# A rarely taken path of TensorE as a loop over pairs of groups, more unread products, and two weight splits placed later

### What is the reference?

```python
x = L0_attn_x                                                # 8 x 256 x 256, float32
x = x + 0.5 * _L0_ffn_ref(_layernorm(x), router_w, w1, v1, w2)   # 64 experts, top 8, capacity 32
x = x + _L0_attn_ref(_layernorm(x), Wq, bq, Wk, bk, Wv, bv, Wo, bo)  # 16 heads of 128, 4 key/value heads
x = x + 0.5 * _L0_ffn_ref(_layernorm(x), router_w, w1, v1, w2)
```

```python
pos = jnp.arange(R) - starts[e_s]
valid = pos < C
xg = jnp.zeros((E, C, D), x.dtype).at[e_s, pos_c].add(jnp.where(valid[:, None], x[tok_s], 0.0))
h = jax.nn.silu(jnp.einsum('ecd,efd->ecf', xg, w1)) * jnp.einsum('ecd,efd->ecf', xg, v1)
y = jnp.einsum('ecf,efd->ecd', h, w2)
```

### What was edited?

TensorE's general path is written as one body for a pair of groups, the first pair ahead of a loop and the others in it: 32 matmuls stand in the program in place of 128. The unread products before the test go from 14 to 18. VectorE makes the low parts of weight pieces 1 and 2 after it has normalised the first four tiles, not before the test; ScalarE makes the high part of piece 4 after its copies of the summed tokens, with piece 5.

```diff
@@ ScalarE @@
             expert_layer(0)
-            for n in range(2, 5):
+            for n in range(2, 4):
                 split_high(n)
             act.wait_ge(small_loaded, 64)
...
-            split_high(5)
+            for n in range(4, 6):
+                split_high(n)
@@ VectorE, expert_layer @@
-                if layer == 0:
-                    split_low(1)
-                    split_low(2)
-                else:
+                if layer == 1:
                     dve.wait_ge(bank_summed, 2 + 1)
@@ VectorE, before attention @@
             dve.wait_ge(x_final, 4)
             normalise_tokens(0)
+            for n in (1, 2):
+                split_low(n)
@@ TensorE @@
+            def late_sums(layer, seen, half, parts, start):
+
+                pe.wait_ge(late_marked[layer], seen)
+                for n in range(2):
+                    for low in range(2):
+                        last = sum_wide(bank[0:2], n, onehot[:, 2 + half, :], parts[:, low, :], start and low == 0, low == 1)
+                last.then_inc(late_summed[layer], 1)
...
                 if layer == 0:
-                    keep_busy(14)
+                    keep_busy(18)
                 pe.wait_ge(limit_ready, layer + 1)
                 most = nc.tensor.value_load(limit[0:1, 0:1], min_val=0, max_val=T)
...
                             pe.wait_ge(late_added[layer], r)
-                            for g in range(GROUPS):
-                                pe.wait_ge(late_marked[layer], (r - 1) * GROUPS + g + 1)
-                                for n in range(2):
-                                    for low in range(2):
-                                        last = sum_wide(bank[0:2], n, onehot[:, 2 + g % 2, :], y_parts[:, g, low, :],
-                                                        g == low == 0, g == GROUPS - 1 and low == 1)
-                                last.then_inc(late_summed[layer], 1)
+                            for half in range(2):
+                                late_sums(layer, (r - 1) * GROUPS + half + 1, half, y_parts[:, half, :, :], half == 0)
+                            with nc.tensor.Fori(1, GROUPS // 2) as i:
+                                for half in range(2):
+                                    late_sums(layer, (r - 1) * GROUPS + i * 2 + half + 1, half,
+                                              y_parts[:, ds(i * 2 + half, 1), :, :].rearrange("p g a d -> p (g a) d"), False)
```

### What did one profiled run look like?

How to read it: one execution, slowest core, us unless ns; L and a number is a source line. 1 busy time by engine, 2 the same in 40 slices (tenths; PEclk the granted TensorE clock), 3 DMA queues, 4 the chain that set the end, 5 groups by cost and what they waited for, 6 DMA issues and landing times.

```text
span 654.6 us, 12253 instructions
## 1 busy us (share of the span) xinstructions
PE 622.7 (95%) x4604; PEld 539.4 (82%) x4604; DVE 503.5 (77%) x1316; ACT 382.4 (58%) x1040; POOL 61.7 (9%) x83
## 2 busy tenths in 40 slices
PE   8599989999999999999999999999999998997995
PEld 6377777999888899999889999989899997766774
DVE  6836668889997877889777788877788888684663
ACT  5724466667666656665665656666566565561442
POOL 3343000000000000000000000000000002344310
PEclk9789989999999999999999999999999999999999
DMA  8999870000000000000000000000000009675881
GB/s 314 339 412 421 308 263 1 2 1 1 1 2 1 1 2 1 2 0 2 1 2 1 2 0 1 2 2 1 1 2 1 1 1 380 248 251 183 312 317 43
DMA packets 27620, 62.52 MB, mean 96 GB/s; under 512 B 7014, under 2 KB 17382, under 8 KB 27558
## 3 DMA queue, kind: packets, MB, share of 16 engines
q1 hardware_dynamic: 25398, 55.97, 22.7%
q0 software_dynamic: 1664, 5.30, 2.2%
q10 hardware_dynamic: 496, 0.43, 0.3%
HBM read 54.34 MB, written 7.34 MB: 94 GB/s over the span
## 4 chain that ended last, share of the span: by engine, by line
PE 83%; DVE 11%; ACT 2%; DMA 2%; issue 1%; another core or an unknown queue 0%; POOL 0%; POOLq 0%; SPq 0%; DVEq 0%; ACTq 0%
PE bank L1431 20%; PE bank L1433 19%; PE bank L1432 19%; PE bank L1487 8%; PE bank L1220 4%; PE bank L1273 4%; PE bank L1283 2%; PE bank L1192 2%; PE bank L1228 1%; DVE ln L824 1%; DVE probsT_lo L1119 1%; DVE negmax L1084 1%; DMA slots<-token_table,slot_index 1%; DVE struck L902 1%; PE bank L1299 1%
## 5 line engine op out<-in xcount | busy, mean ns | idle before, releaser
L736 ACT ACTIVATE probs<-bank,negmax 128x256 f32<-128x256 f32 x256 | 121.4, 494 | 0.9 <-DVE negmax L1084 0.9
L744 ACT CAST probsT_hi<-bank 128x512 fp32r<-128x512 f32 x128 | 68.7, 590 | 70.7 <-PE bank L1487 70.7
L719 ACT ACTIVATE o_hi<-bank,bv 128x512 fp32r<-128x512 f32 x64 | 44.2, 690 | 66.7 <-PE bank L1433 66.7
L1119 DVE TENSOR_TENSOR probsT_lo<-bank,probsT_hi 128x512 fp32r<-128x512 f32 x128 | 81.9, 681 | 0.7 <-ACT probsT_hi L744 0.7
L1084 DVE TENSOR_REDUCE negmax<-bank 128x2 f32<-128x512 f32 x128 | 81.7, 680 | 0.0
L1092 DVE TENSOR_SCALAR probs<-probs,rowinv 128x256 f32<-128x256 f32 x256 | 73.5, 351 | 2.3
L1431 PE MATMUL bank<-wo_hi,o_hi 128*128 128x256 f32 x256 | 73.1, 285 | 0.0
L1433 PE MATMUL bank<-wo_hi,o_lo 128*128 128x256 f32 x256 | 72.6, 284 | 0.0
L1432 PE MATMUL bank<-wo_lo,o_hi 128*128 128x256 f32 x256 | 72.3, 282 | 0.0
L1070 DVE SCALAR_TENSOR_TENSOR o_lo<-bank,bv,o_hi 128x512 fp32r<-128x512 f32 x64 | 48.0, 750 | 28.4 <-ACT o_hi L719 28.3
L1487 PE MATMUL bank<-ident,probs 128*128 128x128 f32 x512 | 66.4, 273 | 0.9 <-DVE probs L1092 0.9
(11 more groups left out here) (192 smaller groups left out, 1451.4 us busy)
## 6 DMA issues: line engine op xcount, KB each, us to landing
up_r_<-up_in SPq DMA_DIRECT2D x16, 768.0 KB
down_r_<-down_in SPq DMA_DIRECT2D x14, 512.0 KB
up_q<-up_in SPq DMA_DIRECT2D x8, 768.0 KB, 8.8
up_o<-up_in SPq DMA_DIRECT2D x6, 768.0 KB
down_q<-down_in SPq DMA_DIRECT2D x8, 512.0 KB, 9.5
token_table<-xn SPq DMA_DIRECT2D x12, 256.0 KB, 2.4
down_o<-down_in SPq DMA_DIRECT2D x6, 512.0 KB
x<-x_in SPq DMA_DIRECT2D x4, 512.0 KB, 5.6
```

The lines of the kernel that those rows point to most:

```text
L719: nc.scalar.activation(dst, src, ACT.Identity, bias=bias).then_inc(work_high, 1)
L736: nc.scalar.activation(probs[:, n % 2, t, :], scores_ps[head][:, qt * S:qt * S + S], ACT.Exp, bias=negmax[:, n % 2, t:t + 1], accum_out=ro ...
L744: nc.scalar.copy(probsT[0][:, head].rearrange("p c s -> p (c s)"), probsT_ps[head][:]).then_inc(probsT_high, 1)
L1119: nc.vector.tensor_tensor(probsT[1][:, head].rearrange("p c s -> p (c s)"), probsT_ps[head][:], probsT[0][:, head].rearrange("p c s -> p ( ...
```

### How fast was the old version?

| | us |
|---|---|
| time, median of 3 runs (lowest to highest) | 652.16 (651.82 to 652.92) |
| profiled execution, its own time | 656.69 |
| span of the profiled execution | 654.6 |
| TensorE busy | 622.7 (95%) |
| VectorE busy | 503.5 (77%) |
| ScalarE busy | 382.4 (58%) |

### What happened to the run time?

Change in run time: -0.27%.

| | before | after |
|---|---|---|
| time, median (lowest to highest), 16 runs each | 653.58 us (651.82 to 655.55) | 651.48 us (650.50 to 652.89) |
| ratio, 95% interval | | 0.9973 (0.9965 to 0.9981) |
| span of the profiled execution | 654.6 us | 648.7 us |

The account below looks back on a forecast made before the run. TensorE was taken to bound the whole kernel (95% busy). Taking the tiles some 0.9 us sooner and most of 1.7 us from the clock, together 1.5 to 2.7 us, gave 650.2 us, with a range of 649.0 to 652.5 us.

Parts of the forecast that it names:

- TensorE was held by its own jump, not by VectorE's tiles, as the profile's label said: Before attention: TensorE's 2.21 us idle came from its sequencer loading the limit and jumping over 128 untaken matmuls.
- The jump costs by the length of what it skips, 128 matmuls against 32: At the test before attention: cutting the skipped body from 128 to 32 matmuls was expected to make the jump mostly cheap.
- VectorE's chain moves 0.5 us: Before attention: with two splits off VectorE's path, the chain giving normalised tiles moves about 0.5 us, tiles ready by 89.2.
- ScalarE sets when the tiles are taken, near 90.2: Before attention: ScalarE, free near 90.1 after its table load, takes transposed tiles about 90.2 instead of 91.13, some 0.9 us.
- The clock gives back 1.7 us: After the idle time: clock at 0.55 for 3.80 us costs 1.7 us; most should go with idle under a microsecond.
- TensorE carries the gain through attention: From the passage onward: the 1.5 to 2.7 us gained before attention was expected to be carried through attention by TensorE.
- Eighteen products in place of fourteen: Before the transposes: eighteen unread products instead of fourteen make 36 rows, 4.2 us, ending at 89.1.
- The moved splits: Two splits leave VectorE's path to the statistics; moved, they may delay the transposed tiles' low half a little (2 x 0.68 us).

### Why was the prediction partly right: the time and the jump were, the price per length was not?

The forecast was 650.2 us (649.0 to 652.5) from 652.16 us, with 0.68 on faster. Measured were 651.48 against 653.58 us, a ratio of 0.9973 (0.9965 to 0.9981). The main cause of the gain is the shorter body of TensorE's general path: with the loop alone the kernel took 0.9983 of before (0.9973 to 0.9993), and with all of the change but the loop 0.9992 (0.9976 to 1.0008), which no longer differs from before. By the profiles most of that gain lies at the end of the kernel, and not where the forecast looked for it. Against the second, more typical profile of the kernel before, the kernel after is 2.0 us shorter; 1.4 us of these lie in the last microseconds and 0.27 us in the passage to attention. With the loop alone the passage took 10.10 us, no less than the 9.94 us of that profile, and the end 6.3 us in place of 7.7.

- *TensorE was held by its own jump, not by VectorE's tiles, as the profile's label said.* Right. Before, the record of the jump ran from 86.88 to 90.33 us and the transposes began at 90.38, 1.65 us after the end of the first tile; after, the jump took 0.23 us and there was no idle time. With only 3.5 MB of weight loads held back, TensorE's program unchanged, the wait vanished and the jump took 0.36 us.
- *The jump costs by the length of what it skips, 128 matmuls against 32.* This step failed. With the full body in place the wait was nothing in one profile and 1.61 us in the next of the same program; with 64 matmuls it was 1.40 us, and nothing once every instruction stood 60 places further on. The instructions come in packets of 16 KB, 256 instructions. The wait is for the block with the target: in four profiles with a wait it ended 1.4 to 1.6 us after that block's packet had arrived. The loop saves the wait since it keeps the target (1729) in the block of the jump (1642). The Trainium skill, page "Runtime: NRT & Kernel Launch", section "Instruction fetch mechanics", says that instructions are refilled in 16 KiB blocks of 256, and that a taken branch to a target outside a window of two such blocks has to wait until the target's block is fetched. The trace agrees on the size, with its 39 packets of 16 KB. The target here lies only one block ahead, inside such a window, and TensorE waited for it all the same when the packet was late (3.45 us for the jump), and not when it was early (0.36 us); here the measurement decides.
- *VectorE's chain moves 0.5 us.* It moved 0.37 us against the products (3.05 us from their start to the first tile's, 3.42 before). *ScalarE sets when the tiles are taken, near 90.2.* Right: 89.98 us, right behind its table load and the small activation after it. Counted from the start of the products that is 1.0 us sooner, where the forecast had 0.9.
- *The clock gives back 1.7 us.* Mis-sized. From the taking of the tiles to the first q the kernel took 5.65 us before and 4.45 after, so 1.2 us, in the profile on which the forecast rested. That profile was not typical: its own time of 656.69 us lies above all 16 runs of that kernel. In the second one the clock was 1.00 throughout the passage, after an idle time of 1.48 us in place of 2.21, and the passage took 9.94 us instead of 11.89, only 0.27 us more than after.
- *TensorE carries the gain through attention.* Right: from the first q to the second layer's slot products it is 494.5 us in both.
- *What the sum left out* is the end of the kernel. The second layer has the same test and body; its jump fetches instructions while the last results are stored, and the stretch from the first copy of the sums to the end took 7.9 and 7.7 us in the two profiles of the kernel before, and 6.3 us in all three with the pair loop. Two packets on queue 8 ran in it before, none with the pair loop. The second profile of the kernel before had a span of 650.75 us against 648.73 after, and 1.4 of these 2.0 us lie there. That the packets cause it is argued from the DMA records and not shown: in both profiles of the kernel before, the last packet ran beside the kernel's last store, which landed 3.3 us after its issue, and in the other nine profiles the packets were done by then, or there were none, and it landed in 1.7 to 2.1 us. But with the weight loads held back the stretch took 7.4 us with a last store of only 1.7 us, and with the unrolled body in place it took 6.4 to 6.9 us with four more unread products, or with sixty more instructions, ahead of it. No run took that jump away by itself.
- *Eighteen products in place of fourteen.* The forecast counted them as filling the idle time. They were not needed: with fourteen the kernel took 0.9975 of before (0.9963 to 0.9987), with eighteen 0.9973. *The moved splits* can't be told from nothing: the loop alone took 0.9983, the loop with the splits and fourteen products 0.9975, and the intervals overlap.

So the forecast's range held a sum of which one term was too large for a typical execution (the clock) and one was missing (the end). That the two errors partly cancelled, and the time came out inside the range, is luck. One point stays open, and it bears on the cause. With the unrolled body 60 instructions further on, the profiled execution had no wait and a short end of 6.4 us and took 651.16 us, but the median of ten was 653.67 us, that of the kernel before; what the others lost was not seen. So the shorter body is shown to give the gain, and the late block to make the wait; that the wait and the end together are the whole gain in the median is not shown.

### What carries over to other kernels?

A long body that is not taken costs nothing by its length, but it may put the target of the jump into a block of instructions that isn't there yet; look for the packets on the instruction queue, and keep a jump that matters within one block, or away from a stretch in which the DMA is full. Look at every place where the same code stands, the last jump of the program too. And take a wait's size from more than one profile before it goes into a sum: the same kernel showed 2.21 and 1.48 us, with and without a drop of the clock.

### What was not expected of the hardware?

- The same program waited 0 us in one execution and 1.61 us in another; the arrival of one 16 KB packet differed by 2.4 us (86.16 and 88.57 us).
- From the end of that packet to the first instruction behind the jump it took 1.4 to 1.6 us, in four of four waits; at the last jump, from the end of a packet to the end of the jump's record, 1.49 us in five of five.
- The jump itself, with its target in the block being run, took 0.21 to 0.24 us; with the target in the next block, already there, 0.22 to 0.45 us.
- With the DMA share at 1.02 in 84 to 88 us the block came at 88.2 to 88.9 us in the kernel before; with 0.08 it came at 84.2 us.
- The granted clock fell to 0.55 after 2.21 us of idle TensorE and stayed at 1.00 after 1.61 us, as the second profile with the unrolled body and eighteen products shows (the columns are those of the rows of the stretch above):

```profile
91.20:95.00 3.80, 3.67 (x21) 2.91 (x19) 2.21 (x4) 2.33 (x5) 0.00 (x0) 1.00 0.47 167
```
